# Attention with its denominator matmuls spread over the chunk, a reciprocal taken by GpSimd, and exponentials in operations of three banks

### Which function is being tuned?

```python
# B=4, C=256, H=W=48, N=H*W=2304, heads h=8, head size d=32
qk = _conv1x1(x, w_qk, b_qk).reshape(B, h, 2 * d, N)
v4 = _conv1x1(x, w_v, b_v)
pe = _dwconv3x3(v4, w_pe, b_pe)          # 9 taps
v = v4.reshape(B, h, d, N)
q, k = (qk[:, :, :d, :], qk[:, :, d:, :])
attn = jnp.einsum('bhdi,bhdj->bhij', q, k) * SCALE
attn = jax.nn.softmax(attn, axis=-1)
out = jnp.einsum('bhdj,bhij->bhdi', v, attn)
out = out.reshape(B, C, H, W)
return _conv1x1(out + pe, w_proj, b_proj)
```

### What was edited?

The exponentials go in 24 operations of three banks each instead of 36 of one, two and three. TensorE is 9 scores ahead instead of 7, and its order is six scores, two key tiles of values, six scores, one of values and a place for denominators (D). Six such groups make a chunk. Key tiles 11, 14 and 17 go directly into the denominators, at the places of the groups 3, 4 and 5; the two sums of the chunk before are taken at the places of the groups 0 and 1 (in the last chunk of a batch at its end), so the place of group 2 is empty. VectorE adds 15 key tiles instead of 14, into sums that are held twice. ScalarE copies the raw output and the denominators out of PSUM, and GpSimd takes the reciprocal as a power of -1.

```diff
-        SIZES = (1, 2, 3)
-        AHEAD = 7
-        ORDER = "SSSSSPSSSSSSSPP"
-        DIRECT = 4
+        SIZES = (3,)
+        AHEAD = 9
+        ORDER = "SSSSSSPPSSSSSSPD"
+        GROUPS = NT // ORDER.count("P")
+        DIRECT = (11, 14, 17)
         ACCS = 2
-        ADDED = NT - DIRECT
-        ADDS = ADDED - ACCS
+        ADDED = [kt for kt in range(NT) if kt not in DIRECT]
+        ADDS = len(ADDED) - ACCS
+        COPY_AT = 3
+        DEN_AT = 13
...
+                    pool.wait_ge(raw_done, 1 + n + 1)
+                    pool.wait_ge(den_out, 1 + n + 1)
+                    nc.gpsimd.tensor_tensor(rden[:, 0:w], den[:, 0:w], minus[:, 0:1].to_broadcast([P, w]), ALU.pow).then_inc(den_done, 1)
                     pool.wait_ge(den_done, 1 + n + 1)
-                    pool.wait_ge(raw_done, 1 + n + 1)
...
-                for kt in range(ACCS, ADDED):
-                    add_probs(b, cb, kt)
-                for step in range(6):
+                for at in range(ACCS, len(ADDED)):
+                    add_probs(b, cb, at)
+                for step in range(TAPS):
                     convolve(b, cb, step)
-                dve.wait_ge(pv_done, 7 + (n + 1) * NT)
-                dve.wait_ge(o_stored[i], 1 + (b * (CPB // 2) + cb // 2) * 16)
-                nc.vector.tensor_copy(o_sb[:, i, 0:w], ps_o[:, 0:w]).then_inc(raw_done, 1)
-                for step in range(6, TAPS):
-                    convolve(b, cb, step)
-                dve.wait_ge(den_mm, 1 + n + 1)
-                dve.wait_ge(scaled, 1 + n)
-                nc.vector.reciprocal(rden[:, 0:w], ps_d[:, 0:w]).then_inc(den_done, 1)
...
+            def copy_output(b, cb):
+                g, c, i, w = where(cb)
+                act.wait_ge(pv_done, 7 + (b * CPB + cb + 1) * NT)
+                act.wait_ge(o_stored[i], 1 + (b * (CPB // 2) + cb // 2) * 16)
+                nc.scalar.activation(o_sb[:, i, 0:w], ps_o[:, 0:w], ACT.Identity).then_inc(raw_done, 1)
+
+            def copy_denominator(b, cb):
+                w, n = where(cb)[3], b * CPB + cb
+                act.wait_ge(den_mm, 2 + n + 1)
+                act.wait_ge(den_done, 1 + n)
+                nc.scalar.activation(den[:, 0:w], ps_d[:, 0:w], ACT.Identity).then_inc(den_out, 1)
+
+            def one_batch(b, final):
                 for cb in range(CPB):
-                    exponentials(b, cb, range(OPS))
+                    exponentials(b, cb, range(COPY_AT, DEN_AT))
+                    if cb:
+                        copy_denominator(b, cb - 1)
+                    exponentials(b, cb, range(DEN_AT, OPS))
+                    if cb < CPB - 1:
+                        exponentials(b, cb + 1, range(COPY_AT))
+                    elif not final:
+                        exponentials(b + 1, 0, range(COPY_AT))
+                    copy_output(b, cb)
+                    if cb == CPB - 1:
+                        copy_denominator(b, cb)
...
+            def denominators(b, cb, group):
+                kt = (group + 1) * (NT // GROUPS) - 1
+                if kt in DIRECT:
+                    direct(b, cb, kt)
+                elif cb and group < ACCS:
+                    summed(b, cb - 1, group)
+                if group == GROUPS - 1 and cb == CPB - 1:
+                    for turn in range(ACCS):
+                        summed(b, cb, turn)
```

More of the change, by code:

```diff
@@ L494, in adds_until_free @@
         def adds_until_free(kt):
-            return kt + 1 if kt < ACCS else kt - ACCS + 1
+            at = ADDED.index(kt)
+            return at + 1 if at < ACCS else at - ACCS + 1
         k_sb = [k_first, sb("ak", [P, HG, N], F32R)]
@@ L500, in conv_attention @@
         probs = sb("aprobs", [P, RING * HG, QW])
-        sums = sb("asums", [P, ACCS, HG, QW])
+        sums = sb("asums", [P, 2, ACCS, HG, QW])
         mx = sb("amx", [P, KEY_UNITS, HG * BLOCKS])
@@ L507, in conv_attention @@
         ones = sb("aones", [P, HD])
+        den = sb("aden", [P, QW])
         rden = sb("arden", [P, QW])
@@ L533, in conv_attention @@
         raw_done = sem("a_raw_done")
+        conv_step = sem("a_conv_step")
+        den_out = sem("a_den_out")
         den_done = sem("a_den_done")
-        conv_step = sem("a_conv_step")
         scaled = sem("a_scaled")
@@ L611, in _ @@
             pool.sem_inc(scaled, 1)
+            pool.sem_inc(den_done, 1)
             nc.gpsimd.memset(minus[:], -1.0).then_inc(consts_set, 1)
@@ L629, in _ @@
             dve.sem_inc(max_done, 1)
-            dve.sem_inc(raw_done, 1)
-            dve.sem_inc(den_done, 1)
             dve.sem_inc(conv_step, 1)
@@ L663, in take_maxima, with add_probs @@
                 last.then_inc(diag_done, 1)
-            def add_probs(b, cb, kt):
+            def add_probs(b, cb, at):
                 w, n = where(cb)[3], b * CPB + cb
-                slot, acc = kt % RING * HG, kt % ACCS
+                kt, acc = ADDED[at], at % ACCS
+                total = sums[:, cb % 2, acc, :, 0:w]
+                slot = kt % RING * HG
                 dve.wait_ge(exp_done, 3 + n * OPS + op_of[kt * HG + HG - 1] + 1)
-                if kt < 2 * ACCS:
+                if at < 2 * ACCS:
+                    start = ADDED[at - ACCS] % RING * HG
+                    first = probs[:, start:start + HG, 0:w]
                     dve.wait_ge(den_mm, 1 + n)
-                    start = (kt - ACCS) % RING * HG
-                    first = probs[:, start:start + HG, 0:w]
-                else:
-                    dve.wait_ge(add_done, 1 + ADDS + n * ADDS + kt - 2 * ACCS + 1)
-                    first = sums[:, acc, :, 0:w]
-                nc.vector.tensor_tensor(sums[:, acc, :, 0:w], first, probs[:, slot:slot + HG, 0:w], ALU.add).then_inc(add_done, 1)
+                else:
+                    first = total
+                    dve.wait_ge(add_done, 1 + ADDS + n * ADDS + at - 2 * ACCS + 1)
+                nc.vector.tensor_tensor(total, first, probs[:, slot:slot + HG, 0:w], ALU.add).then_inc(add_done, 1)
             def convolve(b, cb, step):
@@ L727, in _ @@
             act.sem_inc(exp_done, 3)
+            act.sem_inc(raw_done, 1)
+            act.sem_inc(den_out, 1)
             def exponentials(b, cb, ops):
@@ L733, in exponentials @@
                     for kt in sorted({t // HG, (end - 1) // HG}):
-                        if kt >= RING:
-                            act.wait_ge(pv_done, 7 + n * NT + kt - RING + 1)
-                            act.wait_ge(add_done, 1 + ADDS + n * ADDS + adds_until_free(kt - RING))
-                        else:
[L738 to L742, removed]
+                        act.wait_ge(pv_done, 7 + n * NT + kt - RING + 1)
+                        old, before = (kt - RING, 0) if kt >= RING else (kt + NT - RING, 1)
+                        if old in DIRECT:
+                            act.wait_ge(direct_mm, 1 + len(DIRECT) + (n - before) * len(DIRECT) + DIRECT.index(old) + 1)
+                        else:
+                            act.wait_ge(add_done, 1 + ADDS + (n - before) * ADDS + adds_until_free(old))
                     act.wait_ge(score_mm, 1 + n * OPS + o + 1)
@@ L746, in exponentials @@
                                          scale=SCALE).then_inc(exp_done, 1)
-            with act.Fori(0, B) as b:
-                for cb in range(CPB):
-                    exponentials(b, cb, range(OPS))
+            def copy_output(b, cb):
[9 more added lines that the diff above has]
+            def one_batch(b, final):
+                for cb in range(CPB):
+                    exponentials(b, cb, range(COPY_AT, DEN_AT))
[9 more added lines that the diff above has]
+                        copy_denominator(b, cb)
+            exponentials(0, 0, range(COPY_AT))
+            with act.Fori(0, B - 1) as b:
+                one_batch(b, False)
+            one_batch(B - 1, True)
         @block.tensor
         def _(pe):
-            for counter in (max_mm, score_mm, direct_mm, den_mm):
+            for counter in (max_mm, score_mm):
                 pe.sem_inc(counter, 1)
+            pe.sem_inc(den_mm, 2)
+            pe.sem_inc(direct_mm, 1 + len(DIRECT))
             pe.sem_inc(pv_done, 7)
@@ L803, in values, with direct, summed @@
                 last.then_inc(pv_done, 1)
-            def denominators(b, cb):
+            def direct(b, cb, kt):
                 w, n = where(cb)[3], b * CPB + cb
[L807 to L811, removed]
-                last.then_inc(direct_mm, 1)
[L813 to L818, removed]
+                if kt == DIRECT[0]:
+                    pe.wait_ge(den_out, 1 + n)
+                for h in range(HG):
+                    last = nc.tensor.matmul(ps_d[h * HD:(h + 1) * HD, 0:w], ones[:], probs[:, kt % RING * HG + h, 0:w],
+                                            start=(kt == DIRECT[0]), stop=False)
+                last.then_inc(direct_mm, 1)
+            def summed(b, cb, turn):
+                w, n = where(cb)[3], b * CPB + cb
+                acc = (len(ADDED) + turn) % ACCS
```

(16 more changed lines are left out.)

### What does the profiler show before the change?

The page is one execution under the profiler, slowest core; times in us unless marked ns, Lnnn a source line. Parts: engine busy times, 40 slices in busy tenths (PEclk is TensorE's granted clock), DMA queues, the critical chain, the costliest instruction groups (busy, mean ns, idle before and its releaser), DMA issues. The chain is left out here.

```text
span 3027.6 us, 51756 instructions
## 1 busy us (share of the span) xinstructions
PE 2729.9 (90%) x17369; PEld 1680.7 (56%) x17369; DVE 2276.2 (75%) x3083; ACT 1665.0 (55%) x2320; POOL 483.1 (16%) x317
## 2 busy tenths in 40 slices
PE   6887999999999999999999995999974989899973
PEld 6774444444444444444444443666653888888862
DVE  7654899988999889998999993667763666666753
ACT  4556778777777777787877771434420212222212
POOL 2332111101111101111111111112340000000026
PEclk9998999999999999999999997989976999999985
DMA  6985422412314223142331105523312222222226
GB/s 232 304 298 173 97 61 62 96 42 63 75 47 97 66 61 85 41 104 54 72 85 41 41 21 173 174 76 101 88 58 66 71 62 70 70 70 69 69 80 197
DMA packets 181130, 288.48 MB, mean 95 GB/s; under 512 B 19624, under 2 KB 157296, under 8 KB 176752
## 3 DMA queue, kind: packets, MB, share of 16 engines
q1 hardware_dynamic: 173936, 266.02, 32.3%
q0 software_dynamic: 6912, 18.88, 2.0%
HBM read 166.50 MB, written 108.92 MB: 91 GB/s over the span
## 5 line engine op out<-in xcount | busy, mean ns | idle before, releaser
L745 ACT ACTIVATE aprobs<-ass 128x960 f32<-128x960 f32 (+5 forms) x1440 | 1223.5, 957 | 342.8 <-PE ass L787 342.8
L676 DVE TENSOR_TENSOR asums<-asums,aprobs 128x1920 f32<-128x1920 f32 (+1 forms) x400 | 831.6, 2148 | 0.1
L2354 ACT ACTIVATE erelu<-eph,eb 128x480 f32<-128x480 f32 x192 | 127.1, 662 | 522.1 <-PE eph L2439 489.4
L801 PE MATMUL aso<-aprobs,v_first 128*32 128x480 f32 (+1 forms) x2880 | 328.8, 559 | 0.0
L801 PE MATMUL aso<-aprobs,av 128*32 128x480 f32 (+1 forms) x2880 | 328.1, 558 | 0.0
L621 POOL TENSOR_TENSOR ao<-ao,arden 128x480 f32<-128x480 f32 (+1 forms) x40 | 100.9, 2523 | 1343.3 <-DVE arden L712 1343.3
L2452 PE MATMUL epy<-ew,ehid 128*120 128x256 f32 x2304 | 284.7, 285 | 12.2 <-DVE ey L2398 11.8
L2452 PEld LDWEIGHTS epy<-ew,ehid 128*120 128x120 f32 x2304 | 278.9, 186 | 14.2 <-DVE ey L2398 13.4
L2439 PE MATMUL eph<-ext,ew 128*128 128x480 f32 x1152 | 256.6, 382 | 10.3 <-DVE ew L2368 6.2
L787 PE MATMUL ass<-q_first,k_first 128*128 128x480 f32 (+1 forms) x864 | 228.4, 395 | 19.2 <-issue 15.4
L2439 PEld LDWEIGHTS eph<-ext,ew 128*128 128x128 f32 x1152 | 216.3, 190 | 43.9 <-issue 10.9
(11 more groups left out here) (202 smaller groups left out, 3112.1 us busy)
## 6 DMA issues: line engine op xcount, KB each, us to landing
ew_in<-w SPq DMA_DIRECT2D x16, 1024.0 KB, 9.5
slots<-fzeros SPq DMA_DIRECT2D x18, 640.0 KB, 6.9
ex<-slots SPq DMA_DIRECT2D x24, 480.0 KB, 6.0
results<-ey SPq DMA_DIRECT2D x24, 480.0 KB, 3.9
cx<-x SPq DMA_DIRECT2D x12, 768.0 KB, 7.5
qh<-chi SPq DMA_DIRECT2D x24, 384.0 KB, 3.2
kh<-chi SPq DMA_DIRECT2D x24, 384.0 KB, 3.8
ql<-clo SPq DMA_DIRECT2D x24, 384.0 KB, 4.3
```

The costliest lines, as they stand in the source:

```text
L676: nc.vector.tensor_tensor(sums[:, acc, :, 0:w], first, probs[:, slot:slot + HG, 0:w], ALU.add).then_inc(add_done, 1)
L745: nc.scalar.activation(probs[:, slot:slot + end - t, 0:w], ps_s[:, t % BANKS:t % BANKS + end - t, 0:w], ACT.Exp, scale=SCALE).then_inc(exp ...
L801: last = nc.tensor.matmul(ps_o[h * HD:(h + 1) * HD, 0:w], v_sb[g][:, kt, h * HD:(h + 1) * HD], probs[:, kt % RING * HG + h, 0:w], start=(k ...
L2354: nc.scalar.activation(relu[:, f % 2], ps_h[f % 4][:, 0:RW], ACT.Relu, bias=b1_sb[:, e, f:f + 1]).then_inc(relu_done, 1)
```

### How long did it take before?

| what | before |
|---|---|
| median of 3 runs | 3025.55 us (3021.41 to 3035.45) |
| the profiled execution | 3029.37 us, span 3027.6 us |
| TensorE busy over the span | 2729.9 us (90%) |
| VectorE, ScalarE, GpSimd busy | 2276.2 us (75%), 1665.0 us (55%), 483.1 us (16%) |
| exponentials, line 745, all widths | x1440, 957 ns each |
| adds into the sums, line 676, 1920 wide | x400, 2148 ns each; the first two of a chunk x80, 2431 ns |
| reciprocal on VectorE, line 712 | x40, 3038 ns each |
| multiplication on GpSimd, line 621 | x40, 2523 ns each |
| copy of the raw output on VectorE, line 707 | x40, median 658 ns, from 308.6 to 1818.8 us |

### Did it help?

The edit cost 91.0% of the run time.

The changed kernel took 5786.62 us (median of 4 runs, 5778.98 to 5790.02) against 3028.72 us for the kernel before (median of 4 runs, 3021.41 to 3035.45): a ratio of 1.910, 95% interval 1.905 to 1.916. It is 2758 us slower.

What follows compares the result with a forecast made beforehand. TensorE was taken to bound the attention (busy 397.4 of 400 us). 31 us less, 22 and 5 back, about 4 at the tail and by ScalarE's copies: nothing to 15 us gained; waits taken slightly shorter, forecast 3013 us, range 2995 to 3031.

Steps and rivals of the forecast that it cites:

- GpSimd's power stays off the path, except for some microseconds after the last chunk: GpSimd's reciprocal was claimed not to delay TensorE, except some microseconds after the last chunk; no duration was given for it.
- One denominator group less, at most 31 us gained: TensorE's stream loses one of six denominator groups a chunk, 0.81 us each: at most 31 us; spreading the others changes no length.
- A wait of 0.5 us for ScalarE where the place of denominators is empty: TensorE waits about 0.5 us for score banks at each of 48 empty denominator places, giving back 20 to 24 us.
- VectorE off the path: VectorE swaps a reciprocal and a copy (3.0 and 0.7 us) for an add of 2.1 us, without delaying TensorE.
- 5 us lost for its last add at batch ends: At the four batch ends both sums are wanted soon after VectorE's last add, costing some 5 us more.
- The way to a slower kernel that I named: ScalarE's operations and copies hold TensorE 0.2 us or more in each of 240 groups: about 3045 us; slower by over 0.5%: 0.10.

### Why was the prediction wrong?

The forecast was 3013 us (2995 to 3031), and the kernel took 5787. The main cause is GpSimd's power, which takes the reciprocal of the denominators: 40 of them, 78.0 us each at 480 columns and 2989 us in all, where a chunk of the kernel before lasted 38.7 us. Point by point:

- **That GpSimd's power stays off the path, except for some microseconds after the last chunk: the step that failed.** It had no duration behind it. I reasoned that GpSimd was idle most of a chunk of 40 us, and took the power for something like the multiplication next to it (2.5 us). It takes 78.0 us, twice the chunk, so it could not stay off any path, and behind the last chunk alone it took 61.5 us at 384 columns. The trace of the kernel before had the price: the same operation, for the norms (there to the power of -0.5), in two sizes. These rows are from its groups by shape on GpSimd:

```profile
L1112 POOL TENSOR_TENSOR frstd<-fveps,fmhalf 128x3 f32<-128x3 f32 x24 | 20.6, 858 | 162.0 <-DVE fveps L1179 161.8
...
L326 POOL TENSOR_TENSOR crstd<-cveps,cmhalf 128x2 f32<-128x2 f32 x4 | 2.8, 706 | 28.7 <-DVE cveps L243 28.7
```

  One column more costs 152 ns. From 3 to 480 columns that is 0.858 + 477 x 0.152 = 73 us, an estimate 6% from what was measured. The name of the group in the profile (TENSOR_TENSOR) doesn't tell a power from a multiplication; the line of the kernel does. The Trainium skill, "GPSIMD Engine Reference", section 3.1, puts a two-input addition at 4497 ns for 2048 elements, from which an estimate is 2.2 ns each. The trace agrees for the multiplication: it took 1.19 us for 480 columns while VectorE stood still, 2.5 ns each. The power took 65 times as long as that.
- **That the power makes the loss** is shown from both sides: with a multiplication of the same operands in its place, so the reciprocal left out, and all else changed the kernel took 3028 us, and the kernel before with the power alone took 5284.
- **Why 78 us cost 113 a chunk.** SyncE issues the load of the queries behind the store of the output that waits for the power, and TensorE stood 2513 us in all for these loads. With the loads put ahead of the store the changed kernel took 4756 us, 81.3 us a wide chunk, which is GpSimd's own 78 plus its scaling and addition. With the power over half the columns it took 4355: each microsecond of it counts in full.
- **One denominator group less, at most 31 us gained: right as a term, but not the whole term.** A group of work with denominators also got shorter by another way: 12 scores and 3 key tiles with one denominator group take 6.48 us in the new order, where the old took 5.85 + 0.82 = 6.67 (12 scores and 3 key tiles from 1001.11 to 1006.96 us; the four denominator groups and two sums of a chunk from 1010.29 to 1015.23, 0.82 each). That is 0.2 us in each group, which I took for unchanged. The two rows at which these stretches end, from TensorE's timeline of the kernel before:

```profile
1006.96 1.77 PE L787 MATMUL ass<-aq,ak 128*128 128x384 f32 x7
...
1015.23 1.15 PE L787 MATMUL ass<-aq,ak 128*128 128x384 f32 x5
```

- **A wait of 0.5 us for ScalarE where the place of denominators is empty: right.** In the kernel with the multiplication, after the empty place a block of six scores and the wait in it took 2.06 us instead of 1.49, 0.57 more. ScalarE's operation began 0.95 us after the first of six scores (973.41 against 972.46 us), near the 0.8 for three scores and 0.2 for handing over that I had taken. Five groups of 6.48, one of 5.67 and this 0.57 make 38.64 us a wide chunk. With the multiplication and the loads ahead of the store most wide chunks took 38.6, where the kernel before mostly took 39.6 to 40.0.
- **VectorE off the path, and 5 us lost for its last add at batch ends: the first right, the second hardly seen.** In the run with the multiplication TensorE's weight loads waited 1.8 us in all for VectorE's adds, and its matmuls not at all.
- **What I didn't see at all** is what the late denominators do to the load of the queries. The output now ends a third of a chunk later, and with it the load behind it in the queue. With the multiplication in place this took back what the rest of the change gave: 3028 us with the loads behind the store, 2994 with them ahead. That 3028 lies inside my range doesn't confirm the rest of the sum. Two terms that it lacks cancel in large part there: the groups that got 0.2 us shorter, which over 240 groups is an estimate of 45 us, and the late loads, which cost 32. With a VectorE reciprocal of 3.15 us in the loop, taken up late behind its adds, and the loads behind the store the kernel took 3312.
- **The way to a slower kernel that I named** (ScalarE's banks holding TensorE in every group, 3045 us) was the wrong one: with the multiplication TensorE's matmuls waited for ScalarE 45 times, 14.1 us in all.

### What carries over to other kernels?

Before work moves to another engine, find the same operation of that engine in the trace, in two sizes, and scale it to the new size; an idle engine is no reason until the new instruction fits into its idle time. Follow the result of a moved step to its last reader, and on to everything issued behind that reader in the same queue: here a store that nobody hurried held the next queries. And where a closed loop of waits is close to the chunk's length, moving one step of it later costs like making it longer.

### What did the hardware show that I had not expected?

- GpSimd's power of float32 took 162 to 165 ns a column from 192 to 480 columns.
- GpSimd's multiplication of 480 columns took a mean of 1.19 us in the kernel after and 2.90 us before, the same instruction. After, VectorE stood idle while it ran (for instance from 2143.31 us); before, VectorE was mostly adding. The Trainium skill, "GPSIMD Engine Reference", section 2, says that GpSimd's port to SBUF is shared with VectorE. The difference fits that, though no run changed only what VectorE did meanwhile.
- After a stand of 72 us, until 2040.00 us, TensorE came back at a lower granted clock. Busy time by engine in two stretches of the kernel after, whose last four columns are GpSimd, clock, DMA share and GB/s:

```profile
2041.00:2045.00 4.00, 4.00 (x19) 0.76 (x18) 0.00 (x0) 1.37 (x1) 0.00 (x0) 0.53 1.07 214
2046.00:2080.00 34.00, 33.71 (x230) 14.74 (x229) 24.26 (x12) 28.99 (x24) 14.76 (x1) 1.00 0.15 30
```

  Its timeline, the first values behind that stand:

```profile
2041.49 3.42 PE L830 MATMUL aso<-aprobs,av 128*32 128x480 f32 x16
```

  A mean of 0.53 is, but for a rest, the lower of its two levels, 1.2 GHz; 1.00 is 2.4 GHz. The first two key tiles of values took 3.42 us here instead of the 1.82 at the higher level, and between 2.4 and 3.4 us behind the 37 stands. That costs 0.6 to 1.6 us a stand, little beside the stand itself.
